# Four PSUM banks instead of five between layer 2 and its scaling in a CIN recommender kernel

**Profiler page.** One profiled execution on the slowest core, in us unless ns is written; L12 is line 12 of the kernel. 1 busy time (PEld: TensorE's weight loads), 2 busy tenths in 40 slices (PEclk: granted clock), 3 DMA queues, 4 the chain that ended last, 5 costly groups with the idle time before them and its releaser, 6 DMA issues.

```text
span 685.7 us, 10858 instructions
## 1 busy us (share of the span) xinstructions
PE 642.7 (94%) x2866; PEld 491.2 (72%) x2866; DVE 535.4 (78%) x1309; ACT 490.4 (72%) x1674; POOL 496.7 (72%) x499
## 2 busy tenths in 40 slices
PE   0498699999999999999999999999999999999997
PEld 0156377777777777777777777778777777777877
DVE  0467498989898887879798887988799787977870
ACT  1146378888787777778787776777787777878871
POOL 6857489899999787887879887886888874552320
PEclk9999899999999999999999999999999999999999
DMA  8349312122121213030120303021130303000000
GB/s 206 87 102 268 92 35 64 56 49 71 32 88 28 91 17 101 9 106 7 39 80 16 103 13 107 3 73 46 24 96 13 106 8 108 2 2 1 0 1 1
DMA packets 52511, 40.30 MB, mean 59 GB/s; under 512 B 26664, under 2 KB 36726, under 8 KB 52449
## 3 DMA queue, kind: packets, MB, share of 16 engines
q1 hardware_dynamic: 42289, 35.76, 18.4%
q0 software_dynamic: 5120, 1.29, 1.7%
q10 hardware_dynamic: 5040, 2.56, 1.5%
HBM read 9.95 MB, written 1.31 MB: 16 GB/s over the span
## 4 chain that ended last, share of the span: by engine, by line
PE 87%; SPq 6%; DMA 4%; POOL 1%; issue 1%; ACT 0%; DVE 0%; DVEq 0%
PE ybank L428 20%; PE ybank L430 20%; PE ybank L429 20%; PE l1bank L396 12%; PE gbank L408 5%; PE aux L473 5%; DMA bounce<-rows 1%; SPq L248 1%; SPq L241 1%; POOL rows L286 1%; PE aux L500 1%; DMA x0per<-bounce 1%; DMA x0per<-x0per 1%; SPq L237 1%; PE gbank L384 1%
## 5 line engine op out<-in xcount | busy, mean ns | idle before, releaser
L594 ACT ACTIVATE prod<-ybank,x0pos 128x128 f32<-128x128 f32 x1536 | 417.1, 381 | 72.3 <-PE ybank L430 45.6
L428 PE MATMUL ybank<-w2h,x1h 128*128 128x512 f32 (+1 forms) x640 | 263.7, 412 | 10.9 <-DVE scaled L738 9.3
L738 DVE SCALAR_TENSOR_TENSOR scaled<-ybank,x0pos,scaled 128x128 f32<-128x128 f32 x704 | 198.8, 342 | 65.7 <-PE ybank L430 64.9
L430 PE MATMUL ybank<-w2h,x1l 128*128 128x512 f32 (+1 forms) x640 | 248.2, 388 | 0.0
L429 PE MATMUL ybank<-w2l,x1h 128*128 128x512 f32 (+1 forms) x640 | 247.8, 387 | 0.0
L286 POOL DMA_INDIRECT rows<-in_table,row_ids x160 | 175.9, 1099 | 42.2 <-issue 35.7
L744 DVE TENSOR_TENSOR added<-prod,added 128x512 f32<-128x512 f32 x192 | 172.3, 898 | 4.7 <-ACT prod L594 2.6
L317 POOL TENSOR_TENSOR both<-scaled,added 128x512 f32<-128x512 f32 x63 | 81.7, 1296 | 109.3 <-DVE added L744 109.1
L428 PEld LDWEIGHTS ybank<-w2h,x1h 128*128 128x128 f32 x640 | 121.2, 189 | 41.7 <-DVE scaled L738 13.6
L429 PEld LDWEIGHTS ybank<-w2l,x1h 128*128 128x128 f32 x640 | 121.2, 189 | 25.7
L430 PEld LDWEIGHTS ybank<-w2h,x1l 128*128 128x128 f32 x640 | 120.9, 189 | 23.5
(11 more groups left out here) (58 smaller groups left out, 244.4 us busy)
## 6 DMA issues: line engine op xcount, KB each, us to landing
pairs<-x0per SPq DMA_DIRECT2D x80, 234.0 KB
factor<-x0per SPq DMA_DIRECT2D x48, 78.0 KB
rows<-in_table,row_ids POOLq DMA_INDIRECT x160
gram<-in_f ACTq DMA_DIRECT2D x3, 832.0 KB, 11.2
x0per<-x0per SPq DMA_DIRECT2D x32, 78.0 KB
pairs<-x0per SPq DMA_DIRECT2D x16, 156.0 KB
bounce<-rows SPq DMA_DIRECT2D x16, 80.0 KB, 1.6
x0per<-bounce SPq DMA_DIRECT2D x48, 20.0 KB
```

The costliest lines, as they stand in the source:

```text
L428: nc.tensor.matmul(out, x1h[:, p, pos], high, start=True, stop=False)
L430: nc.tensor.matmul(out, x1l[:, p, pos], high, start=False, stop=True).then_inc(y_ready, 1)
L594: done = nc.scalar.activation(prod[:, n % PRODS, j * M:(j + 1) * M], ybank[q % RING][:, j * M:(j + 1) * M], ACT.Copy, scale=x0pos[:, p, i, ...
L738: last = nc.vector.scalar_tensor_tensor(out=scaled[:, slot, cols], in0=ybank[q % RING][:, cols], scalar=x0pos[:, p, i, f:f + 1], in1=start ...
```

**Old kernel.**

| | before |
|---|---|
| median of 3 runs | 686.21 us |
| profiled execution, its own time | 687.57 us |
| span of that execution | 685.7 us |
| PE busy | 642.7 us (94%) |
| DVE busy | 535.4 us (78%) |
| ACT busy | 490.4 us (72%) |
| POOL busy | 496.7 us (72%) |
| chain that ended last | PE 87%, SPq 6%, DMA 4% |
| granted TensorE clock, mean | 0.99 |

**Reference program.**

```python
# e: [512, 39, 16] gathered from 39 tables
x0, xk = e, e
for W in (f0, f1, f2):                       # M = 128 maps each
    z = jnp.einsum('bfd,bgd->bfgd', x0, xk).reshape(b, f * g, d)
    cur = jnp.einsum('bpd,pm->bmd', z, W)
    outs.append(cur)
    xk = cur
result = jnp.sum(jnp.concatenate(outs, axis=1), axis=-1)
h = jnp.concatenate([result, dense_ctx], axis=1)
# three dense layers with relu follow
```

**Modification.** The ring has four banks instead of five; PSUM's eighth bank lies empty. As ten groups are no multiple of four, the bank is chosen by a count of groups that runs through all tiles instead of by q alone. The wait ahead of each group follows RING and so names the group four earlier instead of five.

```diff
-RING = 5
+RING = 4
@@ tensor, tile
                 for q, feats in enumerate(GROUPS):
                     before, back = (q - RING, 1) if q >= RING else (q - RING + NQ, 0)
...
-                    out = ybank[q % RING][:, 0:n]
+                    out = ybank[((c * TPC + tt) * NQ + q) % RING][:, 0:n]
@@ scalar, tile
-                                                    ybank[q % RING][:, j * M:(j + 1) * M], ACT.Copy,
+                                                    ybank[((c * TPC + tt) * NQ + q) % RING][:, j * M:(j + 1) * M], ACT.Copy,
@@ vector, tile
-                                out=scaled[:, slot, cols], in0=ybank[q % RING][:, cols],
+                                out=scaled[:, slot, cols], in0=ybank[((c * TPC + tt) * NQ + q) % RING][:, cols],
```

**Predicted.** The prediction took TensorE to bound the kernel: 49 x 0.19 = 9.3 us plus 15 x 0.85 = 12.8 us made 22.1 us, or 708.3. With 702.5 for a free hand-over, it took 707.0, range 699 to 714.

**Outcome.** New time over old: 1.0222, so slower.

The kernel with four banks takes 702.38 us (median of four runs, 701.82 to 703.38) against 686.64 us for the kernel before beside it: a ratio of 1.0222, 95% interval 1.0189 to 1.0254, or 15.7 us more.

The account below looks back on a forecast made before the run.

Parts of the forecast that it names:

- TensorE sets the time and no later gap takes the wait in: Whole span: nearly all of the chain that ended last is TensorE's matmuls, so waits inside the 64 tiles add to the end.
- The tight reuse is q5's, of the bank of q1, and q6, q7 and q8 (on q2, q3 and q4) have room and move with it: Ordinary tile: q5's load moves from 407.92 to 408.11, 0.19 us later; the other three have 0.1 to 0.5 us to spare.
- The reuses across the slot behind q8: Bank reuses across the slot after q8: claimed to have more than 0.1 to 0.5 us to spare.
- The tiles behind a drain pay several times as much as the others, because VectorE comes late to q1: Fifteen tiles after a layer-1 drain: subtraction and reduction hold VectorE until 350.50, so q5's load waits 0.85 us, against 0.19.
- The size of the wait as it reaches the end: All 64 tiles: 49 x 0.19 = 9.3 us and 15 x 0.85 = 12.8 us, together 22.1 us.
- The hand-over from VectorE's end to the load: Between VectorE's end of q1 and q5's load: 0.09 us, taken from how long ScalarE's result took to reach VectorE.
- the tile that the forecast read: Ordinary tile with q0 at 404.71, q1 scaled until 408.02, q5's load at 407.92; its 0.19 us was applied to 49 tiles.
- the forecast's lower estimate: Whole kernel if the hand-over costs nothing: 49 x 0.10 + 15 x 0.76 = 16.3 us, 702.5.

**Why the prediction was right in its mechanism and 4.6 us too high.**

The main cause of the 15.7 us is one wait. In each tile TensorE works ten groups of features, q0 to q9, each into one PSUM bank of the ring. With four banks its weight load for q5 has to wait until VectorE has scaled q1 of the same tile. Moving that wait alone, in a kernel with all five banks, took 703.51 us, as much as the four-bank kernel (702.38) within the noise; all waits four groups back but a spare bank for q5 took 688.64, against 686.95 before. Where the loss fell: 9.3 of 14.7 us in 14 tiles behind a layer-1 drain, in which VectorE subtracts and sums the layer-1 bank and so comes late to q1, 0.67 us each, and 0.07 to 0.19 us in each of the other 45.

**TensorE sets the time and no later gap takes the wait in: right.** Tiles 4 to 62 got longer by 14.7 us and the span by 14.4. The median rose by 15.7 (interval 13.0 to 17.4).

**The tight reuse is q5's, of the bank of q1, and q6, q7 and q8 (on q2, q3 and q4) have room and move with it: right.** In the four-bank trace only the distances from q4 to q5 and from q5 to q6 grew by more than 0.03 us on average.

**The reuses across the slot behind q8 have more to spare: wrong, without harm here.** Once q5's wait is gone (the spare bank) or shorter (the sum moved), q3 waits for q9's bank in five tiles, and these tiles are 1.7 to 1.8 us longer in all. The forecast read a tile behind a slot of 3.81 us, not one behind the short slots of 1.84 us, where VectorE is still catching up. The kernel before shows it in tile 32, where VectorE scales q9 of the tile ahead until 358.08 and q3's load starts at 357.63:

```profile
357.22 0.86 DVE L738 SCALAR_TENSOR_TENSOR scaled<-ybank,x0pos,scaled 128x128 f32<-128x128 f32 x3
...
357.63 0.19 PEld L428 LDWEIGHTS ybank<-w2h,x1h 128*128 128x128 f32 x1
```

With five banks q3 waits for q8 and that is harmless; with four the load would come at least 0.45 us too early and wait. In the four-bank kernel q5's own wait, in the tile ahead, gives VectorE that time.

**The tiles behind a drain pay several times as much as the others, because VectorE comes late to q1: right, and shown.** With VectorE's layer-1 sum moved behind its scaling of q1 the four-bank kernel took 695.45 us, 6.9 less; these 14 tiles gave 8.2 back, and the tiles behind them, mainly by the wait of q3, took 1.9 of it. In five banks the same move was worth 0.8.

**The size of the wait as it reaches the end: the step that missed.** The forecast priced a tile by the lateness of q5's weight load, 0.85 us behind a drain and 0.19 elsewhere, 22.1 us in all or 708.3, and shaded that to 707.0 without a reason of its own. The tiles measured 0.67 behind a drain and 0.12 on average elsewhere, 14.7 us in all. Two terms of the forecast were too large. The hand-over from VectorE's end to the load was put at 0.09, as from ScalarE to VectorE; it measured 0.05 (VectorE's end at 357.50, the load at 357.55, in the four-bank kernel). And a late load does not make the matmuls late by as much. Before, the load runs ahead; these are q5's first two matmuls and q6's first in an ordinary tile of the kernel before, behind q5's load at 407.92:

```profile
408.14 0.39 PE L428 MATMUL ybank<-w2h,x1h 128*128 128x512 f32 x1
...
408.37 0.39 PE L429 MATMUL ybank<-w2l,x1h 128*128 128x512 f32 x1
...
408.82 0.39 PE L428 MATMUL ybank<-w2h,x1h 128*128 128x512 f32 x1
```

There the second matmul starts 0.45 us behind the load; in the four-bank kernel, behind a load that had waited, it is 0.34 (357.55 to 357.89). So some 0.11 us of lateness is caught up. Behind a drain 0.85 - 0.04 - 0.11 = 0.70, and the tiles measured 0.67. The kernel before already lost about 0.03 us in most such tiles to q6's load waiting for q1: with five banks and the sum moved they are shorter by that. In the first, second and third tile of each group of four the load comes 0.28, 0.17 and 0.16 us late and the tile is 0.19, 0.09 and 0.07 longer, so the tile that the forecast read, a second one, did not stand for all. The page of the profile says it as well: the loads' waiting for VectorE rose by 20.8 us, near the 22.1 of the forecast, and the span by 14.4. That the time fell on the forecast's lower estimate, 702.5 for a hand-over that costs nothing, is luck: the hand-over does cost 0.05 us, and what brought the time down is the catching up, which that sum did not have.

The Trainium skill, "TensorE: Matmul & The Clock Gate", section "Step-by-step: what each phase is for", says that TensorE can pull a weight load ahead of matmuls in flight, for one when the load goes to the background weight buffer. This case's trace agrees: before the change q5's load starts at 407.92, 0.22 us ahead of its own matmul, while the last matmul of q4 runs. The Trainium skill's "Perfetto Trace Analysis", section "Optimization Strategy", says that the same gap repeated on the engine that should be saturated can mean too few buffers; here that gap is the 0.19 to 0.84 us in front of q5's load, and it goes when q5 has a spare bank.

**What to carry to other kernels.**

Follow the ring reuse by reuse, in each kind of tile: in this kernel one bank fewer cost nothing at nine of ten reuses and 2.2% at the tenth, whose chain runs through two engines. Price a wait by how late the matmuls behind it start, not the weight load. When a wait is removed, look at which one it was shielding: here the next wait took back 1.7 to 1.8 us, and the trace of the kernel before already showed it in the five tiles behind the shortest slots.

**What the runs showed of the hardware that was not expected.**

The matmul behind a weight load that had waited is drawn as 0.50 us instead of 0.39, starting with its load (357.56 beside 357.55). PE's busy time grew by 9.8 us (652.5 - 642.7) with the same 2,866 matmuls. Of this 4.9 us are the longer rows of L428 and 0.7 us those of the other two lines; the other 4.2 us, by my reckoning, are overlap that a stall lays bare, as the matmuls are drawn 0.39 us long but start 0.23 us apart. A reader of the busy share (94% before, 93% after) would miss most of the stall.

In tile 8 with the spare bank VectorE's addition of `prod` to `added` took 1.41 us, where the one that follows in the same timeline, of the same shape, took 0.68. In the trace of the kernel before such long additions go together with GpSimd's work: of the 256 additions of this shape, the 115 during which no GpSimd TENSOR_TENSOR ran took 0.67 to 0.69 us, and the 141 others 0.68 to 2.11 us, 0.94 in the median. In tile 8 it is GpSimd's multiplication into `pairs` (125.05 to 126.33) that runs beside the addition. This is found in the traces and not tested by a run.
